# The keys and values of the second attention prepared inside its own loop, image by image

### What is the reference?

```python
x = _L0_conv_ref(x, ...)                 # scale, qkv, softmax over the last axis, projection, residual
t = _to_tokens(x)
t = t + _L1_attn_ref(_ln_t(t), ...)      # the second attention, below
t = t + _L1_ffn_ref(_ln_t(t), ...)       # 8 experts, weighted
x = _from_tokens(t, x)

def _L1_attn_ref(x, w_qkv, w_proj, qn_w, kn_w):
    B, T, C = x.shape                    # 8, 1024, 128
    HD = 2
    H = C // HD                          # 64 heads
    q, k, v = jnp.split(x @ w_qkv.T, 3, axis=-1)
    q, k, v = [heads(a) for a in (q, k, v)]
    q = _rmsnorm(q, qn_w)
    k = _rmsnorm(k, kn_w)
    att = jnp.einsum('bhtd,bhsd->bhts', q, k) * 2 ** -0.5
    att = softmax(where(causal, att, -1e30))
    y = jnp.einsum('bhts,bhsd->bhtd', att, v)
    return y @ w_proj.T
```

### Which lines change?

The order of the second attention becomes image by image: its four pairs of units (all 64 heads) run before the next image. Only image 0 is prepared ahead of the loop; the keys, variances and values of image b+1 are made while image b is attended. Scores, keys, variances and values share three slots of two PSUM banks, so a chunk is 1024 columns (both sets of four heads) and a pair has 9 chunks, 288 in all, in place of 6 of 1536, 192 in all. The products with the values come in four pieces a pair, behind the chunks 0, 2, 4 and 6 of the next pair. The queries of image 0 are stored and loaded first, the others behind them. Two images are centred beside the end of the first attention, six behind the own rows; squares of images 1 to 7 and the splits of their keys move to VectorE. Each image's results are loaded back as soon as they are complete.

The removed loops over the ten items stand in the kernel above and are left out here.

```diff
-CENTRED_AT = {NPAIR + d: b for b, d in enumerate((-7, -5, -3, -1, 1, 2, 5))}
+CENTRED_AT = {NPAIR: 0, NPAIR + 2: 1}
...
-BANKS = [[(0, 0)], [(1, 0)], [(0, 1), (0, 7)], [(1, 1), (1, 7)], [(0, 2), (0, 6)], [(1, 2), (1, 6)],
-         [(0, 3), (0, 5)], [(1, 3), (1, 5)], [(0, 4), (1, 4)]]
-NBK = len(BANKS)
-BPC = 3
-NCH = NBK // BPC
...
-ORDER = [[(0, 0, 0), (1, 1, 0), (2, 0, 1), (2, 0, 7)],
-         [(3, 1, 1), (4, 0, 2), (3, 1, 7), (4, 0, 6), (5, 1, 2), (5, 1, 6)],
-         [(8, 0, 4), (7, 1, 3), (6, 0, 3), (7, 1, 5), (6, 0, 5), (8, 1, 4)]]
...
+CHUNKS = [[(0, 0)], [(0, 1), (0, 7)], [(0, 2), (0, 6)], [(0, 3), (0, 5)], [(0, 4), (1, 4)],
+          [(1, 0)], [(1, 1), (1, 7)], [(1, 2), (1, 6)], [(1, 3), (1, 5)]]
+NCH = len(CHUNKS)
+CW = SETS * HALF
...
+MASKED = [sum(len(blocks) for blocks in CHUNKS[:c + 1]) for c in range(NCH)]
+WEIGHTED = {0: (0,), 2: (1,), 4: (2, 3), 6: (4, 5, 6, 7)}
...
+LEAD = 2
+AT_K, AT_VAR, AT_V = 0, 9, 18
+def preparing(f):
+    b, at = divmod(f + LEAD, NCH * TURN)
+    return (b + 1, at) if b + 1 < B else (None, None)
+def slots():
+    items = [("xc", b) for b in range(DRAINED, B)]
+    for f in range(-LEAD, NF):
+        if f >= 0:
+            items.append(("chunk", f))
+        b, at = preparing(f)
+        kind = {AT_K: "k", AT_VAR: "var", AT_V: "v"}.get(at)
+        if kind:
+            items.append((kind, b))
+    return items + [("c0", 0), ("va0", 0)]
...
+        def slot(item):
+            return bank((2 * slot_items.index(item) + 4) % 6, 2)
+        def slot_free(pe, item):
+            i = slot_items.index(item) - 3
+            if i < 0:
+                CD.after(pe, {-3: ("ke1", 0), -2: ("kn1", 0), -1: ("val", 0)}[i])
+                if i == -3:
+                    CA.after(pe, ("lv", 0))
+                return
+            kind, n = slot_items[i]
+            if kind == "chunk":
+                pe.wait_ge(d_exp, n + 1)
+            elif kind == "xc":
+                CA.after(pe, ("xc", n))
+            elif kind == "var":
+                CD.after(pe, ("e1", n))
+                CA.after(pe, ("lv", n))
+            else:
+                CD.after(pe, ({"k": "kc", "v": "val"}[kind], n))
...
+            CD.after(sp, ("qlo", 0))
+            store_queries(0, 0, 1)
+            CD.after(sp, ("glo", 0))
+            store_guards(0, 0, 1)
             sp.wait_ge(d_keys_set, 4)
+            for u in range(2):
+                load_keys(u)
+            sp.wait_ge(q_stored, STORES_Q0 * INC)
+            sp.wait_ge(d_set, 1)
+            load_queries(0)
+            for th, b0 in ((0, 1), (1, 0)):
+                store_queries(th, b0, B // 2)
+                store_guards(th, b0, B // 2)
+            for u in range(2, 4):
+                load_keys(u)
             sp.wait_ge(q_stored, STORES_Q * INC)
-            for q in range(2):
-                sp.wait_ge(d_set, 2 + q)
-                load_queries(q)
-                for u in (2 * q, 2 * q + 1):
-                    load_keys(u)
-            def load_next(u):
-                sp.wait_ge(d_qk, (u + 1) * NCH)
-                load_keys(u + 4)
-            for u in range(SOONER):
-                load_next(u)
-            CD.after(sp, ("lo", LAST))
-            store_keys(sp, LAST)
+            sp.wait_ge(d_set, 3)
+            load_queries(1)
...
+            CP.after(pool, ("own1", 0))
+            pool.memset(Qt[0].rearrange("p q h i -> p (q h i)").bitcast(F32), 0.0).then_inc(d_set, 1)
+            pool.memset(V1.rearrange("p b n (s c) -> p (b n s) c", c=VS)[:, :, VS - 1:VS], 1.0).then_inc(d_set, 1)
+            CP.after(pool, ("xc", 3))
+            pool.memset(Qt[1].rearrange("p q h i -> p (q h i)").bitcast(F32), 0.0).then_inc(d_set, 1)
+            for b in range(B):
+                CD.after(pool, ("lo", b))
+                store_keys(pool, b)
+                if b == 1:
+                    CP.after(pool, ("xc", LAST))
+                if b >= 2:
+                    load_attended(pool, b - 2)
+            for b in (B - 2, B - 1):
+                load_attended(pool, b)
...
-                act.activation(ring[:, u % 4, c * BPC * HALF:(c + 1) * BPC * HALF], bank(BPC * ((f + 1) % 2), BPC),
-                               ACT.Exp).then_inc(d_exp, 1)
...
+                    wait(act, d_pv, p - 1)
+                act.activation(ring[:, p % 2, c * CW:(c + 1) * CW], slot(("chunk", f)), ACT.Exp).then_inc(d_exp, 1)
...
+            CA.after(act, ("xc", 0))
+            squared(sq, X[:, 0, :], "sq")
+            CP.after(act, ("k", 0))
+            squared(flat(ss), bank(2, 2), "ss")
+            CP.after(act, ("xco", 0))
+            CA.done(act.activation(xco, bank(0, 2), ACT.Copy), ("xco", 0))
+            squared(sqo, bank(0, 2), "sqo")
+            CP.after(act, ("qo", 0))
+            squared(flat(qs), bank(6, 2), "qs")
+            root(ss, "", 0)
+            inverse_root(ss, "", 0)
+            CP.after(act, ("ko", 0))
+            squared(flat(ks), bank(0, 2), "ks")
+            root(qs, "q", 0)
+            inverse_root(qs, "q", 0)
+            root(ks, "k", 0)
+            inverse_root(ks, "k", 0)
+            CD.after(act, ("n1", 0))
+            CA.done(act.activation(planes[0][:, 0:2, :], kc, ACT.Copy), ("hi", 0))
+            deviation(0)
+            inverse_deviation(0)
+            CD.after(act, ("qn1", 0))
+            CA.done(act.activation(planes_q[:, 0:2, :], nq, ACT.Copy), ("qhi", 0))
+            CD.after(act, ("rs", 0))
+            CA.done(act.activation(planes[0][:, 2:4, :], kc, ACT.Copy), ("md", 0))
+            CD.after(act, ("qrs", 0))
+            CA.done(act.activation(planes_q[:, 2:4, :], qs, ACT.Copy), ("qmd", 0))
+            for b in range(DRAINED, DRAINED + 2):
+                centred(b)
+            CD.after(act, ("guard", 0))
+            CA.done(act.activation(planes_q[:, 6, :], guard, ACT.Copy), ("ghi", 0))
+            CD.after(act, ("grs", 0))
+            CA.done(act.activation(planes_q[:, 7, :], ga, ACT.Copy), ("gmd", 0))
+            for b in range(DRAINED + 2, B):
+                centred(b)
+            for f in range(-LEAD, NF):
+                b, at = preparing(f)
+                if at == AT_VAR + 2:
+                    deviation(b)
+                if at == AT_VAR + 3:
+                    inverse_deviation(b)
+                if at == AT_VAR + 4:
+                    root(ss, "", b)
+                if at == AT_VAR + 5:
+                    inverse_root(ss, "", b)
+                if f >= 0:
+                    exponential(f)
...
+            def keys1(o, b, d):
+                return by_head(half(o, d), wt("qk1")[:, NH1 * (2 + d):NH1 * (3 + d)], X[:, b, :])
+            def variances(o, tiles):
+                for t in tiles:
+                    mm = pe.matmul(o[:, t * NT:(t + 1) * NT], sq[:, t * P:(t + 1) * P], mean_w[:, 0:NT], start=True, stop=True)
+                return mm
+            def values_of(o, b, tiles):
+                for t in tiles:
+                    mm = pe.matmul(o[:, t * P:(t + 1) * P], X[:, b, t * P:(t + 1) * P], wt("v1"), start=True, stop=True)
+                return mm
+            CA.after(pe, ("xc", DRAINED - 1))
             pe.wait_ge(b_exp, 2 * NPAIR)
+            pe.wait_ge(b_out, NSTEP)
+            for th in range(2):
+                own = Yall[:, th * (B // 2):(th + 1) * (B // 2), 0:OWN]
+                CP.done(pe.matmul(bank(th), wt("out"), own, start=True, stop=True), (f"own{th}", 0))
+            for d in range(2):
+                mm = keys1(bank(2, 2), 0, d)
+            CP.done(mm, ("k", 0))
+            for th in range(2):
+                CD.after(pe, (f"own{th}", 0))
+                mm = pe.matmul(bank(th), centre_w[:, :], half(Xo, th), start=True, stop=True)
+            CP.done(mm, ("xco", 0))
+            CA.after(pe, ("sq", 0))
+            CP.done(by_head(bank(4), mean_w[:, 0:NH1], sq), ("vb", 0))
             pe.wait_ge(b_rec, NSTEP)
+            CA.after(pe, ("xco", 0))
+            for d in range(2):
+                mm = by_head(bank(6 + d), wt("qk1")[:, NH1 * d:NH1 * (d + 1)], xco)
+            CP.done(mm, ("qo", 0))
+            CA.after(pe, ("sqo", 0))
+            CP.done(by_head(bank(5), mean_w[:, 0:NH1], sqo), ("vbo", 0))
+            for d in range(2):
+                mm = by_head(bank(d), wt("qk1")[:, NH1 * (2 + d):NH1 * (3 + d)], xco)
+            CP.done(mm, ("ko", 0))
+            CD.after(pe, ("e1", 0))
+            CP.done(variances(bank(4), range(NT)), ("va", 0))
+            CD.after(pe, ("n1", 0))
+            CP.done(values_of(bank(2, 2), 0, range(NT)), ("v", 0))
+            for b in range(DRAINED, B):
+                centred(b)
...
+                p, c = f // NCH, f % NCH
+                slot_free(pe, ("chunk", f))
+                o = slot(("chunk", f))
+                b = p // TURN
+                for j in range(max(len(blocks) for blocks in CHUNKS)):
+                    for s in range(SETS):
+                        if j >= len(CHUNKS[c]):
+                            continue
```

(185 more changed lines are left out.)

553 lines of the change are left out of this document (164 added, 389 removed).

### Where does the old version spend its time?

The page is one execution under the profiler, slowest core; times in us unless marked ns, Lnnn a source line. Parts: engine busy times, 40 slices in busy tenths (PEclk is TensorE's granted clock), DMA queues, the critical chain, the costliest instruction groups (busy, mean ns, idle before and its releaser), DMA issues. The chain is left out here.

```text
span 1023.1 us, 26434 instructions; the slowest of 8 cores (1017.9 to 1023.1 us)
## 1 busy us (share of the span) xinstructions
PE 953.5 (93%) x11115; PEld 449.4 (44%) x11115; DVE 758.1 (74%) x1337; ACT 816.5 (80%) x912; POOL 110.5 (11%) x138
## 2 busy tenths in 40 slices
PE   5689999999999999999999997986999999999998
PEld 3245455455454554554544533652333333333343
DVE  2659999999899999999999563847555555557834
ACT  3688887888888888888876735758999999999672
POOL 2000000000000000000000004786003003031100
PEclk9599999999999999999999999996999999999999
DMA  6001111111111111111111100477523223221101
GB/s 187 1 22 35 30 43 23 31 34 40 25 28 37 36 30 27 38 36 30 26 39 42 23 22 0 125 228 265 143 77 84 69 65 80 70 75 45 27 1 41
DMA packets 57921, 58.34 MB, mean 57 GB/s; under 512 B 17326, under 2 KB 52468, under 8 KB 57804
## 3 DMA queue, kind: packets, MB, share of 16 engines
q1 hardware_dynamic: 53168, 44.74, 17.3%
q0 software_dynamic: 4624, 11.92, 3.4%
q10 hardware_dynamic: 12, 0.00, 0.0%
HBM read 22.55 MB, written 17.29 MB: 39 GB/s over the span
## 5 line engine op out<-in xcount | busy, mean ns | idle before, releaser
L1441 DVE TENSOR_TENSOR arena<-arena 128x1024 f32<-128x1024 f32 x256 | 300.8, 1218 | 31.6 <-DMA arena<-arena 31.3
L899 ACT ACTIVATE arena<-ps 128x1024 f32<-128x1024 f32 x256 | 249.3, 1032 | 32.9 <-PE ps L1112 30.5
L932 ACT ACTIVATE arena<-ps 128x1536 f32<-128x1536 f32 x192 | 258.5, 1656 | 1.8 <-PE ps L1274 1.8
L1589 DVE TENSOR_TENSOR arena<-arena,mask 128x128 f32<-128x128 f32 x512 | 117.6, 292 | 109.1 <-ACT arena L932 109.0
L1492 DVE TENSOR_TENSOR arena<-ps,arena 128x1024 bf16<-128x1024 f32 x128 | 156.0, 1219 | 28.7 <-PE ps L1082 26.7
L872 ACT ACTIVATE arena<-ps 128x1024 bf16<-128x1024 f32 x128 | 131.1, 1025 | 54.5 <-PE ps L1082 52.7
L1294 PE MATMUL ps<-arena 128*9 128x512 f32 (+7 forms) x2048 | 160.6, 410 | 0.6 <-DVE arena L1589 0.6
L1112 PE MATMUL ps<-arena 32*128 32x256 f32 x2048 | 144.9, 378 | 0.0
L1147 PE MATMUL ps<-arena 128*32 128x256 f32 x2048 | 137.2, 385 | 3.4 <-ACT Yall L884 2.4
L1128 PE MATMUL ps<-arena,same 128*32 128x256 f32 x2048 | 137.6, 386 | 0.0
L1274 PE MATMUL ps<-Yall,arena 51*128 51x512 bf16 (+7 forms) x1024 | 119.4, 292 | 14.3 <-ACT arena L932 9.6
(11 more groups left out here) (193 smaller groups left out, 790.8 us busy)
## 6 DMA issues: line engine op xcount, KB each, us to landing
arena<-arena SPq DMA_DIRECT2D x128, 128.0 KB, 2.7
arena<-kst SPq DMA_DIRECT2D x128, 96.0 KB, 2.3
kst<-arena POOLq DMA_DIRECT2D x7, 768.0 KB, 4.7
X<-in_x SPq DMA_DIRECT2D x8, 512.0 KB, 11.6
kst<-arena POOLq DMA_DIRECT2D x7, 512.0 KB, 5.9
attn<-arena SPq DMA_DIRECT2D x120, 18.0 KB
kst<-arena POOLq DMA_DIRECT2D x7, 256.0 KB, 5.8
qst<-arena SPq DMA_DIRECT2D x12, 128.0 KB, 2.5
```

The lines of the kernel that those rows point to most:

```text
L899: act.activation(slots[:, 2 * duo:2 * duo + 2], pair("scores", 2 * t + duo).rearrange("p (n s q) -> p n s q", n=2, s=2), ACT.Exp, scale=SC ...
L932: act.activation(ring[:, u % 4, c * BPC * HALF:(c + 1) * BPC * HALF], bank(BPC * ((f + 1) % 2), BPC), ACT.Exp).then_inc(d_exp, 1)
L1441: dve.tensor_tensor(e, e, spread_r[g % 2].rearrange("p n q -> p (n q)"), ALU.mult).then_inc(b_norm, 1)
L1589: dve.tensor_tensor(v, v, m, ALU.min).then_inc(d_mask, 1)
```

### What were the times without the change?

| | |
|---|---|
| time, median of 3 runs | 1026.45 us (1026.03 to 1026.83) |
| time of the profiled execution | 1025.2 us |
| its span on the slowest core | 1023.1 us (cores: 1017.9 to 1023.1) |
| mean granted TensorE clock | 0.974 to 0.978 |
| TensorE busy | 953.5 us (93%) |
| ScalarE busy | 816.5 us (80%) |
| VectorE busy | 758.1 us (74%) |
| GpSimd busy | 110.5 us (11%) |

### Faster or slower?

New time over old: 1.0146, so slower.

The kernel after takes 1040.72 us (median of 4 runs, 1040.23 to 1041.82) beside 1026.24 us (1024.16 to 1026.83) for the kernel before. The ratio is 1.0146, with an interval of 1.0129 to 1.0164: slower by 14.5 us. The forecast was slower, 1035 us, or 8.6 us. (In the comparisons of the experiments the kernel before took 1023.8 to 1026.2 us where both dies kept an even clock and 1034 to 1140 us where one or both did not, so that the intervals there are wide.)

A forecast was written before the change was run, and what follows sets the result against it. TensorE's 301 us, above ScalarE's 292, was to bound the second attention; with stalls about 310 us replace 258.5, 51 us lost against 43 gained by an earlier start. Net +8 us: 1035 us, range 1012 to 1056.

The forecast's parts named there:

- The start of the loop: Ahead of the second attention: a chain of some 45 us from about 612 us, exponentials from near 658 us, 43 us gained.
- Narrower exponentials: ScalarE in the second attention: 288 exponentials of 1024 columns at 0.97 us make 280 us, 22 more.
- Small work on ScalarE: Roots and deviations inside the loop add some 1.7 us an image, 12 us for seven images.
- Waits in the loop: Second attention: work in bursts of 2 to 3 us, at most two chunks of lead, adds 7 to 10 us of stalls.
- TensorE's capacity: TensorE in the second attention: about 250 us plus 51 us of preparation make 301 us, against ScalarE's 292 us.
- the prediction's rival: Second attention: TensorE absorbs the added matmuls, ScalarE's 292 us set the stage, about 1016 us; faster was given 0.29.

### Why was the prediction right in its direction and short in its size?

**Main cause.** The change takes the preparation of seven images from ahead of the second attention into its loop, where it costs more than it cost ahead. With that preparation left out (image 0's keys and values standing for all) the profiled span was 981.1 us, 42.0 us less than the 1023.1 us before the change. With it inside the loop the span is 1039.0 us, so it costs 57.9 us there. 57.9 - 42.0 is 15.9 us, the difference of the two spans; the times differ by 14.5 us (1026.24 to 1040.72 us). It costs so much because ScalarE, the engine that had filled the loop, now waits for scores: 42.3 us ahead of its exponentials, 1.8 us before the change.

**The start of the loop: right in size, by two misses that cancel.** The prediction counted 43 us: a chain of some 45 us from the end of the first attention at 612 us to the first exponential at 658 us, where the loop had begun at 701 us. The timelines show 43.6 us. The loop began at 698.2 us before and begins at 654.6 us now, both 3 us earlier than it said; and the first attention ends at 607.4 us (615.9 us before, with seven images centred beside its last steps in place of two), so the chain behind it takes 47.2 us.

**Narrower exponentials: too large by 16 us.** It priced 288 exponentials of 1024 columns by those of the first attention, 249.3/256 = 0.97 us, and so had 280 us, 22 more than the 258.5 us of 192 with 1536 columns. Measured in the loop without preparation they take 264.4 us, 6 more. The price came from a stretch in which other work and waits stand between the exponentials, which come there in pairs:

```profile
302.50 1.95 ACT L899 ACTIVATE arena<-ps 128x1024 f32<-128x1024 f32 x2
```

Half of 1.95 us is the 0.97 us. One exponential by itself takes 1.02 us, and each further one behind it adds 0.92 us, as part of it overlaps with the one before; in the loop 14 in a row take 13.15 us. From 1346 ns (258.5/192) to 918 ns (264.4/288) the difference of 512 columns gives 0.84 ns a column, and only some 60 ns are left that depend on the number of instructions. The Trainium skill, ScalarE: Activation LUTs, section "Step-by-step: what each stage is for", gives one element a cycle, measured as 0.833 ns. By the two rows, 0.84 ns a column, this trace agrees.

**Small work on ScalarE: right.** Roots and deviations, priced at 12 us, take 0.52 + 0.52 + 0.32 + 0.20 us an image in the chain of ScalarE's timeline, 11 us for seven.

**Waits in the loop: too small by 30 us and more, the step that failed.** The prediction allowed 7 to 10 us of stalls, on top of the capacity of the two engines. ScalarE's idle time ahead of the exponentials rose to 42.3 us; without the preparation it is 1.9 us. It was not spread thin but sat in a few places of each image of 40 us:

- VectorE splits the next image's keys (1.22 + 0.69 + 1.22 us, with masks between) just ahead of scaling its values (1.22 us), and the scores wait for the PSUM slot that holds the values. TensorE idled 2.12 us, ScalarE 2.47 us. With three of the splits put behind the scaling, no work left out, the kernel took 1025.46 us, 15.3 us less by span, and this wait shrank to 0.36 us. Of the causes listed here it is the only one that is shown with no work left out.
- The means and variances come as a burst on TensorE: 0.80 us of waiting for ScalarE, then another 0.82 us while the granted clock was 0.50. With two matmuls for the variances of an image in place of eight, three quarters of that computation left out, the kernel took 1027.67 us, 13.3 us less by span; some 10 us of that could be the work left out and no wait.
- With both edits it took 1013.48 us, 27.6 us less by span, so the two are separate and account for about half of the 57.9 us. The other half was not taken apart by runs.

**The clock: not foreseen.** TensorE was priced at full speed throughout. In the kernel after, ten of the twelve windows of 20 us from 700 to 940 us show a granted clock of 0.91, with stretches at 1.2 GHz behind the variances (in all of the last six images) and behind the pause of 2.1 us (in five of seven). In the loop without preparation all eleven windows from 700 to 920 us show 1.00. The matmuls in those stretches run longer, and ScalarE waits 0.64 + 0.25 us behind the pause as well. The Trainium skill, TensorE: Matmul & The Clock Gate, section "What's actually happening", has the clock at either half or full, set by how busy the engine was. The windows at 0.50 and 1.00 here agree with the two levels. What share of the 57.9 us the clock has by itself was not isolated.

**TensorE's capacity: too large, and not the limit.** The prediction took about 250 us of scores and products from a stretch where TensorE was busy 19.67 of 20 us, added 51 us for the preparation, and made the 301 us its limit, above 292 us for ScalarE. In the loop without preparation the same scores and products keep TensorE busy 235.7 us (653 to 920 us), 17.5 to 18.2 of every 20 us, where the kernel before shows 252.8 us (698 to 961 us). The number of matmuls is the same within one (3007 and 3008), and so is the mean length of one (410 ns for products, 292 ns for scores); they overlap more without costing ScalarE anything. So the busy time before was more than the work needs, as the prediction's rival had it, in which TensorE absorbs the added matmuls and the kernel takes 1016 us. By these rows an estimate of TensorE's need is 235.7 + 51 = 287 us, and of ScalarE's 264.4 + 11 = 275 us. The loop lasts 322.6 us, 36 us more than the larger of the two, where the prediction allowed 7 to 10 us. This is why the kernel did not come near the 1016 us. Of these 36 us the order of the work on VectorE and the burst of the variances were tested by runs; the slower clock was not tested apart from them.

**The sum.** 43.6 us were gained (43 foreseen), and the loop became 60.0 us longer (51 foreseen). It pays 6 us for narrow chunks (22 foreseen), 11 for small work (12), 40.5 for more idle time (42.3 - 1.8) and 7 for poorer overlap (271.6 - 264.4 us of exponentials); for these last two 18 us were foreseen (310 - 292). That adds up to 65 us. Some 2 us less come from the loop before, in which a step of the splitting of keys kept ScalarE from its exponentials for 2.3 us (at 702 us), and some 2 us from the small work, which overlaps with the exponentials beside it. Two errors of opposite sign, 16 us too much and some 30 us too little, left the forecast at 8.6 us where 14.5 us were measured: its direction stands on a gain that it had right and a cost that it had by a wrong division. That it came so near is in part luck.

### What carries over to other kernels?

When work moves from a stage of its own into a loop that one engine fills, capacity alone can mislead (here 287 us by estimate, 322.6 us measured): look at each shared buffer slot and ask what the engine that frees it has to do first, for the limiting engine pays such a wait once per pass (2.12 us of TensorE became 2.47 us of ScalarE here). Put the instruction that frees a slot ahead of all that is only needed later, here by putting three instructions of an image later, for 15 us, and then see that what was put off is not late in turn (keys from DRAM cost TensorE 4.08 us once). Price an instruction by a stretch in which it runs without gaps; a mean from a stretch with waits holds a lost overlap with it.

### What did the hardware show?

- A pause of TensorE of 2.12 us was followed by a granted clock of 0.65 and 0.50 in the next two windows of 2 us. A matmul group of the same shape (128x448, eight matmuls) took 1.68 us there and 0.94 us at full clock, in the next pair. Such pauses, 2.09 to 2.16 us long, were followed by 1.2 GHz in five of seven images; in the other two the clock stayed at 1.00.
- Variance matmuls that write 8 columns keep the weight loads busy (1.77 of 2 us). The granted clock behind them went to 0.50 in all six images that began at full clock. With the pauses gone the same matmuls were followed by 0.50 in two of the six; with two matmuls of 32 columns in place of the eight, in none.
- Exponentials in a row overlap at their ends. Cutting 192 in 288 cost only 5.9 us of busy time, about 60 ns for each instruction more.
